# Up products of a mixture of experts on two 16-bit parts with a power-of-two scale per pair of experts, and the rounding work reordered

## The edit

The up weights and the normed input become pairs of 16-bit floats. So that the low parts don't get too small, a pair of experts is multiplied by a power of two found from its sum of squares: ScalarE squares and sums along the rows, GpSimd casts the sums to bf16, TensorE sums over partitions with a matrix of ones, and VectorE makes the scale and its inverse with integer arithmetic on the float's bits. The inverse goes into the activation and into the product of gate and up. The buffers move to the kernel's level: pair 0 is loaded, squared, rounded and split during the attention, pair 1 is loaded and squared there, and the raw weights get two buffers of a whole pair. In a pair, both roundings come first, and the inner rows (the hidden activations) are rounded a turn later.

```diff
+def square_up(act, g, u):
+    return act.activation(g.m1_squares[:, :, :], g.m1_raw[:, u, :, :, :].rearrange("p j c n -> p (j c) n"),
+                          ACT.Square, accum_out=g.m1_sums[:, u:u + 1])
+def total(pe, g, bank, u):
+    return pe.matmul(bank[:, SUM_AT + u:SUM_AT + u + 1], g.m1_ones16[:, :], g.m1_sums16[:, u:u + 1],
+                     start=True, stop=True)
+def find_scales(dve, g, bank, u, done, count):
+    dve.tensor_scalar(g.m1_power[:, :], bank[:, SUM_AT + u:SUM_AT + u + 1].bitcast(I32), -0.5 / 2 ** 23, 205.0,
+                      ALU.mult, ALU.add).then_inc(done, 1)
+    dve.wait_ge(done, count + 1)
+    dve.tensor_scalar(g.m1_up[:, u:u + 1].bitcast(I32), g.m1_power[:, :], 2.0 ** 23, None, ALU.mult).then_inc(done, 1)
+    dve.tensor_scalar(g.m1_back[:, u:u + 1].bitcast(I32), g.m1_power[:, :], -2.0 ** 23,
+                      (254 - X_SCALE) * 2.0 ** 23, ALU.mult, ALU.add).then_inc(done, 1)
+def round_experts(act, g, u, j):
+    return act.activation(g.m1_hi[:, u, j, :, :], g.m1_raw[:, u, j, :, :], ACT.Copy, scale=g.m1_up[:, u:u + 1])
+def split_experts(dve, g, u, j):
+    return dve.scalar_tensor_tensor(out=g.m1_lo[:, u, j, :, :], in0=g.m1_raw[:, u, j, :, :],
+                                    scalar=g.m1_up[:, u:u + 1], in1=g.m1_hi[:, u, j, :, :],
+                                    op0=ALU.mult, op1=ALU.subtract)
 # attention: TensorE
+                pe.wait_ge(e_cast, 1)
+                total(pe, g, g.bank[3], 0).then_inc(e_summed, 1)
...
+                pe.wait_ge(e_cast, 2)
+                total(pe, g, g.bank[3], 1)
 # attention: VectorE, between the last division and the residual
+                for j in range(2):
+                    dve.wait_ge(e_rounded, j + 1)
+                    split_experts(dve, g, 0, j)
 # attention: ScalarE, before the values are copied
+                act.wait_ge(e_loaded[0], 32)
+                square_up(act, g, 0).then_inc(e_squared, 1)
 # attention: ScalarE, after the exponentials
+                for j in range(2):
+                    round_experts(act, g, 0, j).then_inc(e_rounded, 1)
+                act.wait_ge(e_loaded[1], 32)
+                square_up(act, g, 1).then_inc(e_squared, 1)
 # mixture: ScalarE, a turn
                 def body(k, u, at):
...
                     for j in range(2):
-                        if at + 2 < PAIRS:
-                            act.wait_ge(gu_done, 4 * k + 2 * j + 2)
-                            round_up(k + 2, u, j)
-                        if at + 1 < PAIRS:
-                            activate(k + 1, j)
-                        if at == 0 and j == 0:
-                            round_hidden(0, 0)
-                    if at + 1 < PAIRS:
-                        act.wait_ge(y_done, k + 2)
-                        round_down(k + 1, 1 - u)
-                        round_hidden(k + 1, 1 - u)
+                        act.wait_ge(gu_done, 4 * k + 2 * j + 2)
+                        round_up(k + 2, u, j)
+                    if at == 0:
+                        activate(1, 1, 0)
+                    round_hidden(k, u)
+                    if at + 3 < PAIRS:
+                        square(k + 3, 1 - u)
+                    if at:
+                        activate(k + 1, 1 - u, 0)
+                    activate(k + 1, 1 - u, 1)
+                    act.wait_ge(y_done, k + 2)
+                    round_down(k + 1, 1 - u)
 # mixture: VectorE, a turn
                     for j in range(2):
-                        if at + 2 < PAIRS:
-                            split_up(k + 2, u, j)
-                        if at + 1 < PAIRS:
-                            hide(k + 1, 1 - u, j)
-                        if at == 0 and j == 0:
-                            weigh(0, 0)
-                            split_hidden(0, 0)
-                    if at + 1 < PAIRS:
-                        split_down(k + 1, 1 - u)
-                        weigh(k + 1, 1 - u)
-                        split_hidden(k + 1, 1 - u)
+                        split_up(k + 2, u, j)
+                    if at == 0:
+                        hide(1, 1, 0)
+                        weigh(0, 0)
+                    split_hidden(k, u)
+                    if at:
+                        hide(k + 1, 1 - u, 0)
+                    hide(k + 1, 1 - u, 1)
+                    if at + 3 < PAIRS:
+                        scale(k + 3, 1 - u)
+                    weigh(k + 1, 1 - u)
+                    split_down(k + 1, 1 - u)
 # mixture: TensorE, a turn, between the up products and the down products
                         up(2, 0, 0)
+                    if at + 3 < PAIRS:
+                        sum_up(k + 3, 1 - u)
                     if at == PAIRS - 1:
                         last_down(k, u)
```

More of the change, by code:

```diff
@@ L1018, with early_experts, sb @@
 B_H, B_HD, B_KV = 32, 16, 8
+M1_H = 192
+def early_experts(nc, ctx, g):
+    def sb(name, shape, dt):
+        return ctx.enter_context(nc.sbuf_tensor("m1_" + name, shape, dt))
+    g.m1_raw = sb("gu_raw", [P, 2, 2, NC, 2 * M1_H], F32)
+    g.m1_hi = sb("gu_hi", [P, 2, 2, NC, 2 * M1_H], F16)
+    g.m1_lo = sb("gu_lo", [P, 2, 2, NC, 2 * M1_H], F16)
+    g.m1_squares = sb("gu_squares", [P, 2 * NC, 2 * M1_H], BF16)
+    g.m1_sums = sb("gu_sums", [P, 2], F32)
+    g.m1_sums16 = sb("gu_sums16", [P, 2], BF16)
+    g.m1_ones16 = sb("ones16", [P, P], BF16)
+    g.m1_power = sb("gu_power", [P, 1], I32)
+    g.m1_up = sb("gu_scale_up", [P, 2], F32)
+    g.m1_back = sb("gu_scale_back", [P, 2], F32)
+X_SCALE = 10
+SUM_AT = 256
+def square_up(act, g, u):
[17 more added lines that the diff above has]
+                                    op0=ALU.mult, op1=ALU.subtract)
 def stage_attn1(nc, g, A):
@@ L1057, in stage_attn1 @@
                  "scores_ready", "probs_ready", "pv_done", "inverted", "divided", "out_done"))
+        e_loaded = [sem(f"e_loaded{u}") for u in range(2)]
+        e_ones_ready, e_squared, e_cast, e_summed, e_scaled, e_rounded, e_split = (
+            sem(n) for n in ("e_ones_ready", "e_squared", "e_cast", "e_summed", "e_scaled", "e_rounded", "e_split"))
         ORDER = list(range(0, B_KV, 2)) + list(range(1, B_KV, 2))
@@ L1081, in _ @@
                 sp.dma_start(wo[:, :, :], A["a1_wo"]).then_inc(wo_loaded, 16)
+                for j in range(2):
+                    sp.dma_start(g.m1_raw[:, 0, j, :, :], A["m1_gu"][j]).then_inc(e_loaded[0], 16)
                 sp.wait_ge(q_placed, 16 * J)
@@ L1086, in _ @@
                                  peakT[B_KV * j:B_KV * j + B_KV, :]).then_inc(peak_placed, 16)
+                for j in range(2):
+                    sp.dma_start(g.m1_raw[:, 1, j, :, :], A["m1_gu"][2 + j]).then_inc(e_loaded[1], 16)
             @block.gpsimd
@@ L1106, in _ @@
                 last.then_inc(v_cleared, 1)
+                pool.memset(g.m1_ones16[:, :], 1.0).then_inc(e_ones_ready, 1)
+                for u in range(2):
+                    pool.wait_ge(e_squared, u + 1)
+                    pool.tensor_copy(g.m1_sums16[:, u:u + 1], g.m1_sums[:, u:u + 1]).then_inc(e_cast, 1)
             @block.tensor
@@ L1194, in _ @@
                     pe.matmul(b, g.zeros[:, 0:P], g.zeros[:, :], start=True, stop=False, skip_group_check=True)
+                pe.wait_ge(e_ones_ready, 1)
+                pe.wait_ge(e_cast, 1)
+                total(pe, g, g.bank[3], 0).then_inc(e_summed, 1)
                 pe.wait_ge(v_cleared, 2)
@@ L1197, in _ @@
                 pe.wait_ge(peak_placed, 16 * J)
+                pe.wait_ge(e_scaled, 3)
                 score(0)
@@ L1221, in _ @@
                 dve.tensor_scalar(peakT[:, :], g.bank[2][0:B_H, 0:L], -1.0, None, ALU.mult).then_inc(peak_taken, 1)
+                dve.wait_ge(e_summed, 1)
+                find_scales(dve, g, g.bank[3], 0, e_scaled, 0)
                 for p in range(PAIRS):
@@ L1249, in _ @@
                     act.activation(probs[:, n % 2, :, :], g.psum[:, 0:4, 0:SEEN], ACT.Exp).then_inc(probs_ready, 1)
+                act.wait_ge(e_scaled, 3)
+                for j in range(2):
+                    round_experts(act, g, 0, j).then_inc(e_rounded, 1)
+                act.wait_ge(e_loaded[1], 32)
+                act.wait_ge(e_squared, 1)
+                square_up(act, g, 1).then_inc(e_squared, 1)
 Y_H, Y_HD = 16, 32
@@ L2257, in stage_moe1 @@
         route_dram = nc.dram_tensor("m1_route_dram", (E, L), F32, kind="Internal").ap()
[L2258 to L2262, removed]
+        x_hi = sb("x_hi", [P, NC, L], F16)
+        x_lo = sb("x_lo", [P, NC, L], F16)
+        gu_hi, gu_lo = g.m1_hi, g.m1_lo
         dn_raw = sb("dn_raw", [P, FC, D], F32)
@@ L2286, in stage_moe1 @@
         weight_loaded = [sem(f"weight_loaded{n}") for n in range(2)]
-        gu_loaded = [sem("gu_loaded0"), sem("gu_loaded1")]
+        gu_loaded = [sem(f"gu_loaded{u}") for u in range(2)]
+        gu_squared, gu_cast, gu_summed, gu_scaled = (
+            sem(n) for n in ("gu_squared", "gu_cast", "gu_summed", "gu_scaled"))
```

(97 more changed lines are left out.)

## What the kernel has to compute

```python
def _moe(x, wg, w1, v1, w2):
    scores = softmax(x @ wg.T)
    weights, idx = top_k(scores, 8)
    weights = weights / sum(weights)
    # for every expert, on the tokens that chose it
    g = ragged_dot(xs, w1, group_sizes)
    u = ragged_dot(xs, v1, group_sizes)
    h = silu(g) * u
    ys = ragged_dot(h, w2, group_sizes)
    # summed over the experts of a token, with its weights
```

## Where the time went without the edit

| | before |
|---|---|
| time, median of 3 | 1458.68 us |
| profiled execution, its own time | 1459.23 us |
| its span | 1457.5 us |
| TensorE busy | 1367.0 us (94%) |
| VectorE busy | 1002.6 us (69%) |
| ScalarE busy | 787.2 us (54%) |
| mean granted TensorE clock | 0.966 of full speed |

### One profiled run, no edit

The page is one execution under the profiler, slowest core; times in us unless marked ns, Lnnn a source line. Parts: engine busy times, 40 slices in busy tenths (PEclk is TensorE's granted clock), DMA queues, the critical chain, the costliest instruction groups (busy, mean ns, idle before and its releaser), DMA issues. The chain is left out here.

```text
span 1457.5 us, 30470 instructions
## 1 busy us (share of the span) xinstructions
PE 1367.0 (94%) x10990; PEld 1014.6 (70%) x10990; DVE 1002.6 (69%) x1666; ACT 787.2 (54%) x1150; POOL 83.6 (6%) x74
## 2 busy tenths in 40 slices
PE   6899999999969899999989999978999678999999
PEld 4566655555536489999977787755666355899998
DVE  7566677666657468666647877876999743676665
ACT  3677777777754446554432232227888302554553
POOL 0000000000012300000011111110000000000000
PEclk9899999999989989999999999987999798899999
DMA  4333444333324077656116333218777120676662
GB/s 155 84 87 86 115 118 86 87 90 87 68 91 148 1 255 275 219 197 209 47 41 191 105 126 115 87 58 174 174 174 174 44 56 4 225 260 210 224 209 98
DMA packets 135903, 191.44 MB, mean 131 GB/s; under 512 B 77066, under 2 KB 98668, under 8 KB 132637
## 3 DMA queue, kind: packets, MB, share of 16 engines
q1 hardware_dynamic: 135837, 190.53, 44.4%
HBM read 154.34 MB, written 17.48 MB: 118 GB/s over the span
## 5 line engine op out<-in xcount | busy, mean ns | idle before, releaser
L174 PE MATMUL psum<-m_x_hi,m_gu_hi 128*128 128x256 f32 x780 | 222.7, 286 | 0.3 <-DVE m_gu_lo L2121 0.3
L175 PE MATMUL psum<-m_x_hi,m_gu_lo 128*128 128x256 f32 x780 | 222.3, 285 | 0.0
L176 PE MATMUL psum<-m_x_lo,m_gu_hi 128*128 128x256 f32 x780 | 222.2, 285 | 0.0
L1582 DVE TENSOR_REDUCE x_peaks<-psum 128x2048 f32 (+1 forms) x64 | 146.4, 2291 | 50.1 <-PE psum L1460 50.1
L174 PEld LDWEIGHTS psum<-m_x_hi,m_gu_hi 128*128 128x128 f32 x780 | 150.7, 193 | 3.4 <-issue 1.9
L175 PEld LDWEIGHTS psum<-m_x_hi,m_gu_lo 128*128 128x128 f32 x780 | 150.7, 193 | 1.5
L176 PEld LDWEIGHTS psum<-m_x_lo,m_gu_hi 128*128 128x128 f32 x780 | 150.6, 193 | 0.0
L1724 DVE TENSOR_TENSOR e_wqp<-e_wqp,x_probs 128x1024 f32<-128x1024 f32 x124 | 141.8, 1220 | 3.4 <-ACT x_probs L1739 3.0
L1739 ACT ACTIVATE x_probs<-psum 128x1024 f32<-128x1024 f32 x128 | 124.1, 1022 | 28.1 <-PE psum L1781 27.2
L486 ACT ACTIVATE x_probs<-psum 128x1024 f32<-128x1024 f32 x128 | 124.4, 1031 | 9.1 <-PE psum L373 8.2
L486 ACT ACTIVATE x_w_raw<-psum 128x1024 f32<-128x1024 f32 x128 | 124.4, 1033 | 6.2 <-DVE x_w_lo L521 4.5
(11 more groups left out here) (340 smaller groups left out, 2768.8 us busy)
## 6 DMA issues: line engine op xcount, KB each, us to landing
m_gu_raw<-in_m_gu SPq DMA_DIRECT2D x41, 768.0 KB, 4.2
e_w<-x_keys_dram SPq DMA_DIRECT2D x45, 512.0 KB, 6.9
m_gu_raw<-in_m_gu SPq DMA_DIRECT2D x18, 1024.0 KB, 4.9
x_ctx_raw<-in_ctxT SPq DMA_DIRECT2D x64, 256.0 KB, 2.8
m_dn_raw<-in_m_down SPq DMA_DIRECT2D x16, 768.0 KB, 4.3
m_dn_raw<-in_m_down SPq DMA_DIRECT2D x18, 512.0 KB, 5.1
x_keys_dram<-x_keys_hi SPq DMA_DIRECT2D x16, 512.0 KB, 3.2
x_keys_dram<-e_wqp SPq DMA_DIRECT2D x16, 512.0 KB, 2.6
```

The costliest lines, as they stand in the source:

```text
L174: pe.matmul(out, a[0], b[0], start=start, stop=False, skip_group_check=True)
L175: pe.matmul(out, a[1], b[0], start=False, stop=False, skip_group_check=True)
L176: return pe.matmul(out, a[0], b[1], start=False, stop=stop, skip_group_check=True)
L1582: dve.tensor_reduce(peaks[:, t, 4 * m:4 * m + 4, bass.ds(k, 1)].rearrange("p h k -> p (h k)"), g.psum[:, at:at + BANKS, :], AX, ALU.max).t ...
```

## On the chip

The kernel now needs 0.53% less time.

The kernel after took 1449.75 us, the median of 4 runs (1447.42 to 1456.66), against 1457.76 us before (4 runs): a ratio of 0.9947, 95% interval 0.9922 to 0.9972. That is 8.0 us faster, by 0.5%. In the second session, with more runs, it was 1451.36 us against 1458.55 us, ratio 0.9952 (0.9933 to 0.9970).

The account below looks back on a forecast made before the run. The prediction took TensorE to bound the second mixture: 13.5 pairs at 0.8 us give 10.8, less 3.1 us of waits in the first pairs, about 7.7 us faster. Forecast 1451 us, range 1445 to 1457.

Parts of the forecast that it names:

- TensorE sets the time in the steady stretch: Second mixture, 1280 to 1420 us: TensorE never idles and its matmuls follow each other with no gap.
- the up products go from 0.120 to 0.108 us: Second mixture: 256-column up products start 0.108 us apart on 16-bit parts, 72 a pair, saving 0.86 us a pair.
- The one-column product that sums the squares gives back 0.05 us a pair: Second mixture, TensorE: summing the squares costs an estimated 0.05 us a pair, leaving a gain of 0.8 us.
- The splits fit into VectorE's wait for the last projection: Attention: splits moved there fit into the 4 us in which VectorE waits for the last projection.
- ScalarE has room for the squares: Attention and mixture: squares fit ScalarE's idle time; about 3 us a pair, with ScalarE busy about half the time.
- the first down product comes 1.6 us later: Mixture start: pair 3's squares are summed ahead of it, putting it at about 1271.7 instead of 1270.1 us.
- a wait of 1.5 us follows a pair later: Mixture start, one pair after the first down product: a smaller wait of about 1.5 us.
- The gap of 4 us before the first down product might drop the clock: Mixture start: clock drop, with ScalarE late for a sum in every pair, gives about 1460 us; no separate chance given.

## Looking back

### Why the prediction was right, and where two of its steps missed

The kernel became faster because the 256-column up products follow each other faster on 16-bit parts: their starts are 0.109 us apart and not 0.120. With the parts put back to 32 bits and everything else of the change kept, the kernel took 1460.01 us, a ratio to before of 1.0011 (0.9992 to 1.0029): no gain is left. With 16-bit parts alone, in the old order, without sums and without work moved to the attention, it took 1448.49 us, 0.9930 of before (0.9911 to 0.9948). So the rate is the cause, and the moved and reordered work shows no gain of its own.

- *TensorE sets the time in the steady stretch; the up products go from 0.120 to 0.108 us, worth 0.86 us a pair of experts.* Right in kind; 0.109 was measured. In size it is 0.75 us: a pair took 12.84 us before and takes 12.09 us on 16-bit parts where no sum of squares stands in it. From pair 2's first down product to the end the trace has 157.95 us against 165.9 before, 8 us less.
- *The one-column product that sums the squares gives back 0.05 us a pair, so 0.8 us stays.* Mis-sized. Ahead of the down products it costs 0.11 us: in the same trace a pair takes 12.20 us with it and 12.09 without. Together with the step above, 0.64 us a pair stays and not 0.8.
- *The splits fit into VectorE's wait for the last projection, and ScalarE has room for the squares.* Right for the splits: in the trace after, from the end of the last exponential to the first residual sum is 7.8 us, as before. The squares took 2.75 us a pair and hold up nothing in steady state; in the first pairs they do.
- *At the start the first down product comes 1.6 us later, since TensorE first sums pair 3's squares, and a wait of 1.5 us follows a pair later.* The waits are there, 1.43 and 1.70 us in the trace. The first down product was nevertheless 0.67 us earlier, counted from the gate logits. This step missed: it took the arrival of the routing weights as fixed. They were multiplied in 3.3 us sooner, of which 1.85 us lie between the issue of their store to DRAM and that of the first load back: 1.53 us and not 3.38. It was 1.53 us in all four profiles with the new order and loads, on 32-bit parts too, and 3.38 and 3.79 us in the two with the old ones, on 32-bit and on 16-bit parts; so the format is not the reason. By pair 1's first down product the kernel was 0.9 us behind; the forecast amounts to 2.7, its two waits of 3.1 less 0.4 for the half pair between.
- *The gap of 4 us before the first down product might drop the clock.* The gap was 1.43 us, as the weights came sooner. In one profile of the kernel after the clock did not fall there. In another the granted clock fell to 0.50 for about 3 us after the second wait, and pair 2's down products began 1.9 us later than in the first.

That the total fits so well is luck. By the trace the 13 pairs behind pair 1's first down product gave 8.6 us where the forecast has 10.4, and the start cost 0.9 us where it has 2.7. The two errors of 1.8 us took each other out: 7.7 us was forecast, the profile has 7.7 from the gate logits on, and the medians have 8.0 and 7.2 in two sessions.

What the waits at the start cost was not fully recovered by any run that keeps the sums. With the sum moved behind the down products the kernel took 1452.79 us against 1451.36 beside it: the gap moved one pair on, and in the profile the clock fell there. That it was the fewer loads ahead of the routing weights that brought them sooner is read from the traces and was not tried by itself; the order of the work changed along with the loads.

### What to carry to other kernels

Where TensorE never idles, read the pace of its products from the distance of their starts, not from their durations: 11 ns on each of about a thousand products were worth 0.7% here with nothing else of the change (1448.49 against 1458.55 us). Before adding rounding, squares or sums for a cheaper format, ask of each which engine waits for it in the first pairs, where nothing runs ahead yet. A wait taken from one place in an order of work often stands at the next one; follow the chain through all engines before counting it as gained.

### What was not expected of the hardware

The place of the one-column product matters: between the 16-bit up products and the 32-bit down products it costs 0.11 us a pair (12.20 against 12.09), behind the down products 0.02 (12.11). Why was not found out.

The clock differed between two executions of the same program. In one it fell to 0.50 at about 1180 us, in the attention, after TensorE had been idle for 1.26 of the 3 us from 1175 to 1178, and the mixture began 5.7 us later than in the other; there it fell to 0.50 inside the mixture instead, after idle times of 1.67 and 1.94 us. Of the four profiles with the new work in the attention two had the fall at 1180 us, of the two without it neither; whether that work makes it likelier stays open. A difference of a few microseconds between two single profiles is therefore no evidence by itself.
